# A graph layer and a two-expert feed-forward layer on one core: second expert region added by an accumulating transfer, expert number read earlier on VectorE

## The diff under test

In the expert stage VectorE reads the expert number of a tile at the top of its loop, ahead of the waits, and does `hidT` before `token_weight` instead of after it. In the combine stage SyncE loads only the first region, into a ring of six buffers; GpSimd issues a second transfer that adds the second region onto the rows already loaded, three blocks ahead; the sum on VectorE is gone, and its other steps are in a new order. The normalised rows lie in PSUM instead of SBUF, and the stores keep a ring of four.

```diff
@@ expert_stage, vector @@
                 for t in range(MT + 3):
+                    if 0 <= t - 2 < MT:
+                        e = dve.value_load(m.expert[0:1, t - 2:t - 1], min_val=0, max_val=NE - 1)
                     if t >= 3:
                         ...
+                    if 0 <= t - 2 < MT:
+                        a = t - 2
+                        dve.wait_ge(s_ht, a + 1)
+                        wait(dve, s_y, a)
+                        for c in range(4):
+                            last = dve.tensor_scalar(hT[:, c, :], tps[a % 2][:, c * P:(c + 1) * P], m.b1t[:, bass.ds(e * 4 + c, 1)], 0.0,
+                                                     ALU.add, ALU.max)
+                        last.then_inc(s_hc, 1)
                     if t < MT:
                         ...
-                    if 0 <= t - 2 < MT:
-                        a = t - 2
-                        e = dve.value_load(m.expert[0:1, a:a + 1], min_val=0, max_val=NE - 1)
-                        dve.wait_ge(s_ht, a + 1)
-                        wait(dve, s_y, a)
-                        for c in range(4):
-                            last = dve.tensor_scalar(hT[:, c, :], tps[a % 2][:, c * P:(c + 1) * P], m.b1t[:, bass.ds(e * 4 + c, 1)], 0.0,
-                                                     ALU.add, ALU.max)
-                        last.then_inc(s_hc, 1)
@@ combine_stage @@
-    RING = 4
+    RING = 6
+    OUT = 4
-        y, norm, scaled, res = sb("y_parts", [P, 2, 2, D], RING), sb("y_norm", [P, 2, D], 3), sb("y_scaled", [P, 2, D], 2), sb("res", [P, 2, D], RING)
-        total = sb("y_sum", [P, 2, D], 3)
+        y, scaled, res = sb("y_sum", [P, 2, D], RING), sb("y_scaled", [P, 2, D], 2), sb("res", [P, 2, D], OUT)
+        norm = [ctx.enter_context(nc.psum_tensor(f"y_norm{i}", [P, 2, D], F32)) for i in range(3)]
...
                 def load(b):
-                    wait(sp, s_y, b - RING + 1)
-                    for k in range(2):
-                        sp.dma_start(y[b % RING][:, k, 0:tiles_of(b), :], row_tiles(m.acc[k * NPAD:(k + 1) * NPAD, :], b)).then_inc(s_in[b % RING], 16)
+                    wait(sp, s_norm, b - RING + 1)
+                    sp.dma_start(y[b % RING][:, 0:tiles_of(b), :], row_tiles(m.acc[0:NPAD, :], b)).then_inc(s_in[b % RING], 16)
                 load(0)
+                load(1)
                 sp.dma_start(gam[:], gamma.rearrange("(a n) -> a n", a=1).to_broadcast([P, D])).then_inc(s_gb, 16)
...
             def _(pool):
+                def add(b):
+                    pool.wait_ge(s_in[b % RING], 16 * (b // RING + 1))
+                    pool.dma_start(y[b % RING][:, 0:tiles_of(b), :], row_tiles(m.acc[NPAD:2 * NPAD, :], b),
+                                   accum_op=ALU.add).then_inc(s_sum[b % RING], 16)
+
+                for b in range(3):
+                    add(b)
                 for b in range(NB):
                     n = tiles_of(b)
+                    if b + 3 < NB:
+                        add(b + 3)
                     pool.wait_ge(s_scaled, b + 1)
...
@@ combine_stage, vector: order within an iteration, a = b - 1 @@
-   reciprocal(a); sum(b); shift(a); statistics(b); scale by gamma(b - 2); aggregate(b)
+   statistics(b); reciprocal(a); aggregate(b); shift(a); scale by gamma(b - 2)
...
-                            last = act.activation(norm[a % 3][:, t, :], total[a % 3][:, t, :], ACT.Identity, bias=shift[a % 2][:, t:t + 1],
+                            last = act.activation(norm[a % 3][:, t, :], y[a % RING][:, t, :], ACT.Identity, bias=shift[a % 2][:, t:t + 1],
```

More of the change, by code:

```diff
@@ L1871, in combine_stage @@
         gam = ctx.enter_context(nc.sbuf_tensor("gamma_sb", [P, D], F32))
-        y, norm, scaled, res = sb("y_parts", [P, 2, 2, D], RING), sb("y_norm", [P, 2, D], 3), sb("y_scaled", [P, 2, D], 2), sb("res", [P, 2, D], RING)
-        total = sb("y_sum", [P, 2, D], 3)
+        y, scaled, res = sb("y_sum", [P, 2, D], RING), sb("y_scaled", [P, 2, D], 2), sb("res", [P, 2, D], OUT)
+        norm = [ctx.enter_context(nc.psum_tensor(f"y_norm{i}", [P, 2, D], F32)) for i in range(3)]
         st, mv = sb("ln2_stats", [P, 2, 6], 2), sb("ln2_mv", [P, 2, 2], 3)
         root, rstd, shift = sb("ln2_root", [P, 2], 2), sb("ln2_rstd", [P, 2], 2), sb("ln2_shift", [P, 2], 2)
-        s_gb, s_y = sem("gamma_in"), sem("y_ready")
-        s_in, s_out = ([sem(f"{n}{i}") for i in range(RING)] for n in ("y_in", "out_stored"))
+        s_gb = sem("gamma_in")
+        s_in, s_sum = ([sem(f"{n}{i}") for i in range(RING)] for n in ("y_first_in", "y_second_added"))
+        s_out = [sem(f"out_stored{i}") for i in range(OUT)]
         s_st, s_mv, s_root, s_rstd, s_shift, s_norm, s_scaled, s_res = (sem(n) for n in (
@@ L1884, in load @@
                 def load(b):
-                    wait(sp, s_y, b - RING + 1)
-                    for k in range(2):
-                        sp.dma_start(y[b % RING][:, k, 0:tiles_of(b), :], row_tiles(m.acc[k * NPAD:(k + 1) * NPAD, :], b)).then_inc(s_in[b % RING], 16)
+                    wait(sp, s_norm, b - RING + 1)
+                    sp.dma_start(y[b % RING][:, 0:tiles_of(b), :], row_tiles(m.acc[0:NPAD, :], b)).then_inc(s_in[b % RING], 16)
                 load(0)
+                load(1)
                 sp.dma_start(gam[:], gamma.rearrange("(a n) -> a n", a=1).to_broadcast([P, D])).then_inc(s_gb, 16)
-                for b in range(1, RING):
+                for b in range(2, RING):
                     load(b)
@@ L1897, in _ @@
                     if b == NB - 1:
-                        sp.dma_start(out[(NT - 1) * P:N, :], res[b % RING][0:LAST, 0, :]).then_inc(s_out[b % RING], 16)
+                        sp.dma_start(out[(NT - 1) * P:N, :], res[b % OUT][0:LAST, 0, :]).then_inc(s_out[b % OUT], 16)
                     else:
-                        sp.dma_start(row_tiles(out, b), res[b % RING][:]).then_inc(s_out[b % RING], 16)
-                for r in range(RING):
-                    sp.wait_ge(s_out[r], 16 * ((NB + RING - 1 - r) // RING))
+                        sp.dma_start(row_tiles(out, b), res[b % OUT][:]).then_inc(s_out[b % OUT], 16)
+                for r in range(OUT):
+                    sp.wait_ge(s_out[r], 16 * ((NB + OUT - 1 - r) // OUT))
             @block.gpsimd
             def _(pool):
+                def add(b):
[4 more added lines that the diff above has]
+                    add(b)
                 for b in range(NB):
                     n = tiles_of(b)
+                    if b + 3 < NB:
+                        add(b + 3)
                     pool.wait_ge(s_scaled, b + 1)
-                    wait(pool, s_out[b % RING], 16 * (b // RING))
-                    pool.tensor_tensor(res[b % RING][:, 0:n, :], scaled[b % 2][:, 0:n, :], m.x1b[:, 2 * b:2 * b + n, :],
+                    wait(pool, s_out[b % OUT], 16 * (b // OUT))
+                    pool.tensor_tensor(res[b % OUT][:, 0:n, :], scaled[b % 2][:, 0:n, :], m.x1b[:, 2 * b:2 * b + n, :],
                                        ALU.add).then_inc(s_res, 1)
@@ L1919, in _ @@
                     a = b - 1
+                    if b < NB:
+                        dve.wait_ge(s_sum[b % RING], 16 * (b // RING + 1))
+                        wait(dve, s_mv, b - 1)
+                        for t in range(tiles_of(b)):
+                            last = dve.bn_stats(st[b % 2][:, t, :], y[b % RING][:, t, :])
+                        last.then_inc(s_st, 1)
                     if 0 <= a < NB:
@@ L1924, in _ @@
                     if b < NB:
[L1925 to L1928, removed]
+                        dve.wait_ge(s_st, b + 1)
+                        wait(dve, s_shift, b - 2)
+                        wait(dve, s_root, b - 2)
+                        for t in range(tiles_of(b)):
+                            last = dve.bn_aggr(mv[b % 3][:, t, :], st[b % 2][:, t, :])
+                        last.then_inc(s_mv, 1)
                     if 0 <= a < NB:
                         dve.wait_ge(s_rstd, a + 1)
-                        wait(dve, s_norm, a - 1)
                         dve.scalar_tensor_tensor(out=shift[a % 2][:], in0=mv[a % 3][:, :, 0], scalar=-1.0, in1=rstd[a % 2][:],
                                                  op0=ALU.mult, op1=ALU.mult).then_inc(s_shift, 1)
[L1934 to L1939, removed]
                     a = b - 2
@@ L1946, in _ @@
                                           ALU.mult).then_inc(s_scaled, 1)
[L1947 to L1953, removed]
             @block.scalar
```

## What the kernel has to compute

```python
def ffn(x, ...):                       # x is the normalised row
    gate_logits = x @ gate_w + gate_b
    topk_vals, topk_idx = jax.lax.top_k(gate_logits, 2)
    topk_w = jax.nn.softmax(topk_vals, axis=-1)
    h = relu(einsum('bsh,ehf->bsef', x, w1) + b1)
    expert_out = einsum('bsef,efh->bseh', h, w2) + b2
    sel = take_along_axis(expert_out, topk_idx[..., None], axis=2)
    y = x + sum(topk_w[..., None] * sel, axis=2)
    mu, var = mean(y), var(y)          # over the 256 numbers of a row
    return (y - mu) / sqrt(var + 1e-5) * gamma + beta

x = x + graph(layernorm(x))
out = x + ffn(layernorm(x))
```

## The kernel as it stood

| what | value |
|---|---|
| median of three runs | 2449.95 us |
| the profiled execution: own time / span | 2450.24 us / 2448.5 us |
| TensorE busy, whole span | 2037.5 us, 83% |
| VectorE busy | 1280.0 us, 52% |
| ScalarE busy | 1100.8 us, 45% |
| GpSimd busy | 424.1 us, 17% |
| 1900 to 2000 us (expert stage): TensorE, VectorE, ScalarE, GpSimd busy | 100.00, 41.59, 35.11, 60.41 us |
| the same stretch: granted clock, transfer engines' busy share | 1.00, 0.40 |
| 2390 to 2410 us (combine stage): TensorE, VectorE, ScalarE, GpSimd busy | 0.00, 17.83, 7.67, 7.58 us |
| the same stretch: transfer engines' busy share, rate | 0.77, 240 GB/s |

### Profiler output for the unedited kernel

One profiled execution on the slowest core, in us unless ns is written; L12 is line 12 of the kernel. 1 busy time (PEld: TensorE's weight loads), 2 busy tenths in 40 slices (PEclk: granted clock), 3 DMA queues, 4 the chain that ended last, 5 costly groups with the idle time before them and its releaser, 6 DMA issues. The chain is left out here.

```text
span 2448.5 us, 39570 instructions
## 1 busy us (share of the span) xinstructions
PE 2037.5 (83%) x11367; PEld 1536.5 (63%) x11367; DVE 1280.0 (52%) x3230; ACT 1100.8 (45%) x1810; POOL 424.1 (17%) x368
## 2 busy tenths in 40 slices
PE   0267999999999999679999999974537999999930
PEld 0145777777777777458888888854425666666620
DVE  3979677777777776442222222224473444443457
ACT  0246777777777777443232232214412333333323
POOL 1500000000000000000000000002323656666633
PEclk9999999999999999899999999986868999999975
DMA  1224211111111111332222222218574343444456
GB/s 48 52 68 136 81 61 61 61 61 61 61 61 61 61 57 58 95 109 77 92 76 81 87 76 90 78 36 291 163 201 106 62 65 62 64 63 64 63 132 205
DMA packets 136958, 213.37 MB, mean 87 GB/s; under 512 B 20885, under 2 KB 113476, under 8 KB 136732
## 3 DMA queue, kind: packets, MB, share of 16 engines
q1 hardware_dynamic: 107292, 160.31, 20.1%
q0 software_dynamic: 25168, 40.61, 9.5%
q10 hardware_dynamic: 4400, 11.31, 1.2%
HBM read 124.35 MB, written 94.25 MB: 89 GB/s over the span
## 5 line engine op out<-in xcount | busy, mean ns | idle before, releaser
L748 PE MATMUL sum_ps_b<-h,counts 128*128 128x512 f32 x2401 | 652.8, 408 | 0.0
L1235 PE MATMUL sum_ps_p<-h,wide 128*128 128x512 f32 x2401 | 558.3, 392 | 8.8 <-DVE wide L1169 8.8
L1235 PEld LDWEIGHTS sum_ps_p<-h,wide 128*128 128x128 f32 x2401 | 448.3, 188 | 100.7 <-DVE wide L1169 9.2
L748 PEld LDWEIGHTS sum_ps_b<-h,counts 128*128 128x128 f32 x2401 | 423.0, 189 | 71.9
L771 ACT ACTIVATE counts<-group_ps 128x784 fp32r<-128x784 f32 x392 | 323.6, 826 | 201.6 <-PE group_ps L739 201.5
L701 DVE TENSOR_TENSOR lo_onehot<-iota,loT 128x1024 bf16<-128x1024 f16 x392 | 268.1, 684 | 0.0
L1329 POOL MEMSET gate_w_sb<- 128x256 f32 x1 | 0.3, 311 | 1422.1 <-POOLq L349 1422.1
L739 PEld LDWEIGHTS group_ps<-key_onehot,lo_onehot 128*128 128x128 bf16 x3136 | 177.3, 116 | 100.7 <-issue 83.7
L739 PE MATMUL group_ps<-key_onehot,lo_onehot 128*128 128x98 bf16 x3136 | 227.6, 215 | 5.7 <-DVE lo_onehot L701 5.7
L1810 PE MATMUL ye_ps<-ew,hidT 128*128 x912 | 226.6, 391 | 1.7 <-DVE hidT L1858 1.7
L1810 PEld LDWEIGHTS ye_ps<-ew,hidT 128*128 128x128 f32 x912 | 163.9, 189 | 98.8 <-issue 81.1
(11 more groups left out here) (258 smaller groups left out, 2103.0 us busy)
## 6 DMA issues: line engine op xcount, KB each, us to landing
counts<-count_bytes SPq DMA_DIRECT2D x49, 784.0 KB, 3.3
bytes_in<-counts SPq DMA_DIRECT2D x49, 784.0 KB, 4.4
y_parts<-moe_sums SPq DMA_DIRECT2D x48, 256.0 KB, 3.2
ew<-in_L_ffn_w ACTq DMA_DIRECT2D x2, 4096.0 KB, 29.2
ew<-in_L_ffn_w SPq DMA_DIRECT2D x4, 2048.0 KB, 16.6
moe_sums<-zero_row POOLq DMA_DIRECT2D x1, 6784.0 KB, 26.2
z_t<-zt_b SPq DMA_DIRECT2D x49, 128.0 KB, 1.7
zt_in<-z_t SPq DMA_DIRECT2D x49, 128.0 KB, 2.1
```

The lines of the kernel that those rows point to most:

```text
L748: last = pe.matmul(s.sum_ps[1 - r][:], counts[1 - r][:, h, :], m.h[:, h, :, :].rearrange("p a d -> p (a d)"), start=(h == 0), stop=(h == N ...
L1235: last = pe.matmul(s.sum_ps[r][:], counts[r][:, h, :], m.h[:, h, :, :].rearrange("p a d -> p (a d)"), start=(h == 0), stop=(h == NT - 1))
```

## Timing with the edit

The edit hardly moved the run time (+0.14%).

The changed kernel takes 2454.01 us (median of 20 runs) beside 2450.7 us for the kernel before (20 runs): a ratio of 1.0014, 95% interval 1.0007 to 1.002. It is slower by 0.14%, where 2443 us was forecast.

A forecast was written before the change was run, and what follows sets the result against it. The prediction took TensorE to pace the expert stage, and transfers and GpSimd to fill the combine stage once VectorE lost its sum. Its terms: 2450 - 13 (expert) + 6 (combine) = 2443 us, range 2426 to 2460.

The forecast's parts named there:

- The expert stage gains 13 us by starting `hidT` 0.1 to 0.3 us earlier: Expert stage: exposed weight load disappears under the preceding product, 0.08 to 0.16 us a tile over 114 tiles, 9 to 18 us.
- the register load of the expert number: Expert stage, VectorE before hidT: claimed to be most of the 0.34 us gap that the trace blames on TensorE.
- The combine stage loses about 0.1 us a block: Combine stage: 0.1 us a block lost, 3 us, plus 3 us before the first statistics; about 6 us lost.
- The price of a packet: Combine stage transfers: an accumulating load costs somewhere between 0.05 us per 1 KB packet and the scatter's 0.155 us a row.
- packet times: Combine stage transfers: with an accumulating load of 256 rows, 2.5 to 4.1 us a block, middle 3.3.
- GpSimd, forecast at 2.9 us a block or more: Combine stage, GpSimd: its 1.27 us addition plus 1.58 us to issue an accumulating transfer, 2.9 us or more.
- the second transfer's latency: Start of the combine stage: the second leg adds 3 us before the first statistics.
- The way to the other side: Combine stage: accumulation costs the scatter's full 0.155 us, a block 4.1 us, 23 us lost, 2460 us; chance of slower 0.24.
- The sum removed from VectorE buys little: Combine stage: removing the 1.21 us sum leaves VectorE about 2.0 us a block, but transfers and GpSimd fill the time.

## Review

### Why the prediction was wrong: the combine stage ran at the pace of a loop that was not looked for

A time of 2443 us was forecast, 7 us faster; the change made the kernel 0.14% slower, 2454.01 us. That the two lie only 11 us apart is no merit of the sum: the expert stage gained 4 us more than forecast (17 for 13) and the combine stage, which writes the result, lost 13 us more (19 for 6). **The main cause:** each accumulating transfer was issued only three blocks ahead, which leaves a loop of 8.1 us for two blocks: the transfer lands (5.2 us), VectorE takes statistics and scales, GpSimd adds the residual, and only then issues the next transfer. A block of the combine stage took 4.03 us instead of 3.27, and the stage lost 19 us, more than the 17 us that the expert stage gained. With the transfer issued four blocks ahead instead of three (one more block of lead), and nothing else changed, the kernel took 2427.85 us.

- *The expert stage gains 13 us by starting `hidT` 0.1 to 0.3 us earlier.* Right in mechanism, a little small. With the expert stage's edits alone the kernel went from 2451.2 to 2434.14 us. `hidT` began 0.19 us earlier, and a tile fell from 4.24 to 4.10 us: 0.14 us x 114 is 16 us. The trace put the 0.34 us of VectorE's idle time ahead of `hidT` down to TensorE, and the forecast read most of it as the register load of the expert number. That was right: reading the number earlier, without the new order, cut this wait from 0.34 to 0.16 us. The forecast credited both edits; either one alone brought a tile to 4.10 or 4.12 us.

- *The combine stage loses about 0.1 us a block, since transfers and GpSimd's issue fill the time that the sum gives back.* This is the step that failed: once running, a block took 4.03 us instead of 3.27, and behind its first statistics the stage took 15.5 us more, where 3 us had been forecast. The price of a packet was right: 0.102 us for an accumulating one, in the middle of the bounds taken, 0.05 us (a plain packet) and 0.155 us (the expert stage's accumulating scatter); the middle was taken for want of a row, so that much is luck. What was built on it was not right: packet times were added up as if an engine carries one at a time, 3.3 us a block. With the transfers issued five blocks ahead the same packets passed at 2.67 us a block, the busy shares of the two queues adding up to 115.7%. The sum is no floor, and in the changed kernel it was not the limit either. GpSimd, forecast at 2.9 us a block or more, was not the limit: 1.25 us for the addition and 1.25 us for the issue, of 4.03. (At 2.67 us a block it is nearly full, 36.5 of 40 us.)

- *No step asked what the transfer waits for and who waits for it.* The forecast counted the second transfer's latency once, 3 us before the first statistics, and that term came out at 3.8 us. It had to be asked once more for the blocks that follow: on which earlier block's work does the issue stand in GpSimd's queue? By the code it stands behind the residual addition of the block four earlier, and that addition stands behind statistics two blocks earlier than those the transfer feeds. Landing time plus the steps between, over two blocks, is the block time; issued four blocks ahead, the turn of 9.2 us spread over three blocks, 3.05 us each. The landing of such a transfer stood in no row of before. The plain load of the stage took 3.2 us there; with the turn's other 2.9 us, as measured after the change, that makes 6.1 us for two blocks, 3.05 us a block beside the old 3.27. So the loop had almost nothing in hand for a landing longer than a plain load's, and it took 2 us longer.

- *The way to the other side, 4.1 us a block and 2460 us, by the scatter's full 0.155 us for a packet.* The block time came nearly true, 4.03 us, the reason did not: a packet took 0.102 us, and with a second transfer that only overwrites (which leaves the sum of the regions out) the kernel still took 2445.42 us, one turn of the loop 7.7 us on average.

- *The sum removed from VectorE buys little.* True in the changed kernel, but for want of lead. The stage can run at under 2.7 us a block in two ways: five blocks of lead (2423.6 us), or plain loads with the sum kept on VectorE away from GpSimd's addition and loads issued earlier (2419.16 us). So the accumulating transfer is not needed for the gain; issued five blocks ahead it costs 12 us beside one that only overwrites.

What stays open: what the 5.2 us of landing consist of. GpSimd's issue, with which it begins, is 1.25 us of it. With the overwriting transfer the landing fell by 0.4 us in the median, and the issue alone by 0.54 us; but that transfer also went in fewer and larger packets (817 for 2.67 MB beside 2627 for 2.54 MB), so the price of the addition itself was not measured. Open too is whether the transfers or GpSimd set the 2.67 us with five blocks of lead.

### What to carry to other kernels

When a change replaces an engine's operation by a transfer, write down the loop that the transfer closes: its landing time, the steps up to the instruction behind which the next one is issued, and how many blocks lie between. That quotient bounds the block time even where no engine is full, here 8.1 us over two blocks, and one more block of lead is the cheapest test of it. A named wait just before an operation with a register operand is worth doubting: here reading the register earlier, and nothing else, took 0.18 us off a wait of 0.34 us that the trace put down to TensorE, and 15 us off the kernel.

### What the runs showed of the hardware

- Busy shares of transfer queues can add up to more than 100%: 60.2% and 55.5% on the same 16 engines, at 281 GB/s, with the accumulating transfers issued five blocks ahead; the changed kernel moved 195 GB/s at 41.7% and 48.3%.
- Two VectorE instructions became longer beside GpSimd's residual addition. The 128x512 sum took 0.67 us while GpSimd was idle and 1.29 us beside the addition; put behind it, it took 0.68 us again, and a shift of 128x2 that met the addition took 0.50 us instead of 0.15 and ended with it. The Trainium skill, "SBUF — State Buffer", section "Who interferes with whom", says that a VectorE instruction with two inputs in SBUF contends with a GpSimd instruction that reads SBUF; the trace agrees, 0.50 us beside 0.15 us for the shift and 1.29 us beside 0.67 us for the sum.
- An accumulating transfer onto rows in SBUF took 0.102 us a 1 KB packet beside 0.057 us for a plain load at the same time, and GpSimd needed 1.25 us to issue it beside 0.71 us for an overwriting one of the same 256 KB, which went in fewer packets (817 for 2.67 MB beside 2627 for 2.54 MB).
